# A sandwich of attention and two local-attention layers, four streams: values of the first block in quarters of the array, mask in 64 by 64 pieces, finer steps, all turned probabilities copied by ScalarE

## Chip, cores and metric

The kernel runs on one core of one Trainium2 chip. The metric is the device time of one execution in microseconds (us). The kernel before took 1094.53 us as the median of 3 runs (1092.38 to 1095.14).

## The reference

The input is 16 sequences of 256 tokens with 128 features, all float32. For each sequence, with `norm` the plain layer norm:

```python
x = x + norm(attn(norm(x)))
x = x + norm(ffn(norm(x)))
# attn: 8 query heads of 64, one key and one value head shared by all of them
q, k = l2norm(xn @ Wq) * 4, l2norm(xn @ Wk) * 4
out = softmax(q @ k.T) @ v                    # over all 256 tokens
out = layer_norm(out @ Wout, out_norm_g)
# ffn: two layers, each with 8 heads of 64
q, k, v = split(shift_token(x) @ wqkv)        # half the features come from the token before
q, k = rotary_xpos(l2norm(q) * q_scale, l2norm(k) * k_scale)
# windows of 64 tokens; a query sees its own window up to itself and 64 keys back
sim = where(masked, -max, q * 8 @ k.T)
x = x + (softmax(sim) @ v) @ wo
a, g = split(layer_norm(shift_token(x)) @ w1 + b1)
x = x + (a * gelu(g)) @ w2 + b2
```

## The kernel before

Everything is written by hand for the five engines, with semaphores. Four streams (`s` = 0 to 3) each take one sequence at a time, for four rounds (`k`), 16 items in all. A stream has its own SBUF buffers and two PSUM banks of 512 float32 each, `BK[:, 0, :]` and `BK[:, 1, :]`. For every engine a generator `parts(s, k)` yields the item's steps in program order: `attention_block`, then for each of two layers `layer_attention(l)` and `layer_ffn(l)`, then `last_norm`. Between two `yield`s a step is not divided. `run_streams` writes the steps of the four streams one after another in the order that the string `TURNS[engine]` gives, one digit for the stream of each step. So the order on each engine is a fixed table, and an engine whose next step waits does not go past it.

A tile is 128 tokens (`t` = 0, 1). The matmul operands are float32, and each float32 matmul is two MATMUL instructions with two LDWEIGHTS; a transpose is one.

**First block** (`attention_block`). TensorE makes q for both tiles (L833, L836) and k and v (L831). ScalarE squares (L394, L401), VectorE sums them (L591) and takes the larger of sum and floor (L593), GpSimd raises to the power -1/2 (L339), VectorE multiplies (L600). After the transposes (L798) each pair of heads (`c` = 0 to 3) goes through: scores as keys by queries (L856, 64 rows of the array by 128 columns), exponentials on ScalarE (L416, 128x512), and then the values:

```python
ins = pe.matmul(BK[:, 0, to:to + DH + 1],
                pa[s][:, c % 2, e, b, cols(t)],
                vone[s][:, b, :], start=(b == 0), stop=(b == TILES - 1))
```

This is L866: the probabilities are held in the array (128 by 128) and the values with a column of ones pass through (65 columns). The result has a sum beside each head; VectorE takes reciprocals (L615) and multiplies (L616). The next pair's scores wait for that (`ao_sb`). After four pairs the normed heads in `o` are transposed (L798 on `tb`, 8 transposes) and ScalarE copies them (L422) for the output projection (L816 with `wout_s`).

**Layers** (`layer_attention`). For each tile, q and k of 512 columns each fill both banks (L878), ScalarE squares all 1024 columns in one instruction (L444), VectorE makes the rotary products in `rotary_products` (L657 of 1024 columns, L663 twice of 512) and the sums in `squared_norms` (L669 of 1024 columns, then L670 against the floor), GpSimd adds the products (L350, 1024 columns) and raises to the power (L354), VectorE multiplies (L678, 1024 columns). After the transposes and copies (L457), `masked(t)` writes the mask into both banks with a bfloat16 matmul of the identity (L897, twice 512 columns), and the scores are added to it: tile 0 with all 128 queries (L925, 64 rows by 128 columns of the array), tile 1 by windows of 64 queries (L936, 64 by 64). Then come the negated maximum (L685), the exponentials with their sums (L466, four of 128 columns for each of two `e`), reciprocals (L690), the multiplication on GpSimd (L361), and the transposes of the probabilities (L952). Of these, the even half is copied by ScalarE (L479) and the odd half by VectorE (L720). The values are L969 and L979 (128 rows by 64 columns), ScalarE copies the result (L484), and the output projection is L816 with `wo_s`. `layer_ffn` has a norm, L1009, the gelu (L497, with its own activation table, so table loads come where it alternates with the exponentials), L751 and L1022.

## Time and profile before

| | |
|---|---|
| median of the runs | 1094.53 us |
| the profiled execution's own time | 1094.92 us |
| its span | 1093.1 us |
| TensorE (PE) busy | 1001.0 us |
| VectorE (DVE) busy | 815.3 us |
| ScalarE (ACT) busy | 721.1 us |
| GpSimd (POOL) busy | 626.0 us |
| mean granted TensorE clock | 0.984 |

The span is the time from the first to the last instruction on the core. Busy is the time in which at least one instruction of an engine runs, so matmuls that run together are counted once: a group's busy time divided by its count is the pace, and the mean duration of one can be longer.

### The profile page before, as it was taken

What the parts mean: (1) busy time and instruction counts of PE and PEld (TensorE: products, weight loads), DVE (VectorE), ACT (ScalarE), POOL (GpSimd) and SP (SyncE); (2) the same over time, 40 slices, a digit from 0 to 9 for tenths busy, and PEclk for the clock granted to TensorE, in tenths of its full rate; (3) what the DMA queues carried; (4) which work ended last, traced back from release to release, by engine and by line L of the source; (5) the groups of instructions that cost most, each with busy time, mean ns of one, the idle gap of its engine ahead of it and who ended that gap; (6) DMA issues with size and microseconds to landing.
All of it is one profiled execution on the core that took longest, in us unless ns stands there. A gap on an engine that the chain in (4) does not pass through costs nothing.

```text
span 1093.1 us, 22033 instructions
## 1 busy us (share of the span) xinstructions
PE 1001.0 (92%) x8344; PEld 749.4 (69%) x8344; DVE 815.3 (75%) x2204; ACT 721.1 (66%) x1978; POOL 626.0 (57%) x408
## 2 busy tenths in 40 slices
PE   5988999898999889998999988999899978999887
PEld 3975775567787557666788666667578855667566
DVE  5378789688657987787774878886875578877786
ACT  4436669867654567878864476788776455877783
POOL 5136857766433766678541485686642257675582
PEclk9999999999999999999999999999999998999999
DMA  6000000000000010000000100000000000010000
GB/s 183 2 1 21 25 6 10 21 11 11 1 16 11 20 25 12 11 11 11 16 7 1 30 10 21 11 20 12 10 1 21 1 1 21 1 31 1 11 21 20
DMA packets 16361, 18.45 MB, mean 17 GB/s; under 512 B 4437, under 2 KB 11393, under 8 KB 16257
## 3 DMA queue, kind: packets, MB, share of 16 engines
q1 hardware_dynamic: 16257, 17.06, 5.9%
q8 instruction: 66, 1.08, 0.4%
q14 instruction: 38, 0.31, 0.1%
HBM read 6.56 MB, written 2.10 MB: 8 GB/s over the span
## 4 chain that ended last, share of the span: by engine, by line
PE 55%; DVE 22%; ACT 17%; issue 3%; POOL 2%; DMA 1%; SPq 1%; POOLq 0%; ACTq 0%; DVEq 0%
ACT ta L466 9%; PE ps L866 8%; PE ps L878 8%; PE ps L798 6%; PE ps L1009 5%; PE ps L856 5%; PE ps L816 4%; PE ps L952 4%; DVE ta L678 3%; DVE nmax L685 2%; DVE tb L663 2%; PE ps L936 2%; DVE st L555 2%; DVE ss L669 2%; PE ps L1022 2%
## 5 line engine op out<-in xcount | busy, mean ns | idle before, releaser
L466 ACT ACTIVATE ta<-ps,nmax 128x128 f32<-128x128 f32 x512 | 180.4, 381 | 55.6 <-DVE nmax L685 55.2
L330 POOL TENSOR_TENSOR rstd<-arg,halfpow 128x2 f32<-128x2 f32 x96 | 73.0, 760 | 229.3 <-DVE arg L564 138.0
L361 POOL TENSOR_TENSOR ta<-ta,rsm 128x512 f32<-128x512 f32 x128 | 149.0, 1173 | 93.8 <-DVE rsm L690 93.5
L354 POOL TENSOR_TENSOR rn<-ss,halfpow 128x16 f32<-128x16 f32 x64 | 195.7, 3059 | 7.3 <-DVE ss L670 5.5
L878 PE MATMUL ps<-wqkv_s,xT 128*128 128x512 f32 x384 | 188.6, 618 | 8.0 <-DVE tb L663 5.4
L350 POOL TENSOR_TENSOR ta<-ta,tb 128x1024 f32<-128x1024 f32 x64 | 152.6, 2384 | 69.5 <-DVE tb L663 69.5
L866 PEld LDWEIGHTS ps<-vone,ta 128*128 128x128 f32 x1024 | 122.9, 194 | 16.9 <-ACT ta L416 9.5
L866 PE MATMUL ps<-vone,ta 128*128 128x65 f32 x1024 | 125.9, 275 | 4.3 <-ACT ta L416 4.2
L878 PEld LDWEIGHTS ps<-wqkv_s,xT 128*128 128x128 f32 x384 | 68.0, 194 | 70.3 <-issue 54.0
L798 PE MATMUL ps<-ident,ta 128*128 128x128 f32 x672 | 97.3, 281 | 20.2 <-DVE ta L678 17.7
L416 ACT ACTIVATE ta<-ps 128x512 f32<-128x512 f32 x128 | 71.7, 606 | 62.7 <-PE ps L856 62.6
L466 ACT ACTIVATION_READ_ACCUMULATOR ta<-ps,nmax 128x1 f32 x512 | 112.8, 220 | 0.0
L685 DVE TENSOR_REDUCE nmax<-ps 128x4 f32<-128x512 f32 x128 | 84.3, 684 | 31.7 <-PE ps L925 16.3
L798 PEld LDWEIGHTS ps<-ident,ta 128*128 128x128 f32 x672 | 76.6, 145 | 43.1 <-DVE ta L678 32.9
L1009 PE MATMUL ps<-xT,w_s 128*128 128x256 f32 (+1 forms) x384 | 99.9, 386 | 1.6 <-ACT xT L491 1.4
L657 DVE TENSOR_TENSOR ta<-ps,tab 128x1024 f32<-128x1024 f32 x64 | 78.1, 1220 | 27.7 <-ACT tc L444 27.5
L444 ACT ACTIVATE tc<-ps 128x1024 f32<-128x1024 f32 x64 | 66.5, 1039 | 42.7 <-PE ps L878 26.4
L339 POOL TENSOR_TENSOR rn<-ss,halfpow 128x9 f32<-128x9 f32 x32 | 57.2, 1799 | 63.4 <-DVE ss L593 63.2
L952 PE MATMUL ps<-ident,ta 128*128 128x128 f32 x512 | 78.4, 283 | 8.6 <-ACT ta L466 7.8
L678 DVE TENSOR_TENSOR ta<-ta,rn 128x1024 f32<-128x1024 f32 x64 | 82.0, 1281 | 0.0
L663 DVE TENSOR_TENSOR tb<-ps,tab 128x512 f32<-128x512 f32 x128 | 81.8, 680 | 0.0
L952 PEld LDWEIGHTS ps<-ident,ta 128*128 128x128 f32 x512 | 58.7, 144 | 31.7 <-ACT ta L466 18.5
(109 smaller groups left out, 2002.0 us busy)
## 6 DMA issues: line engine op xcount, KB each, us to landing
tb<-tb SPq DMA_DIRECT2D x64, 128.0 KB, 2.3
xin<-in_L_attn_x_dram SPq DMA_DIRECT2D x16, 128.0 KB, 2.1
out_dram<-x SPq DMA_DIRECT2D x16, 128.0 KB, 1.8
wqkv_s<-in_L_ffn_wqkv_dram SPq DMA_DIRECT2D x2, 768.0 KB, 8.0
w_raw<-in_L_ffn_w_dram SPq DMA_DIRECT2D x1, 682.0 KB
wo_s<-in_L_ffn_wo_dram SPq DMA_DIRECT2D x1, 512.0 KB, 9.7
wq_s<-in_L_attn_Wq_dram SPq DMA_DIRECT2D x1, 256.0 KB, 2.9
wout_s<-in_L_attn_Wout_dram SPq DMA_DIRECT2D x1, 256.0 KB, 3.4
```

The costliest lines, as they stand in the source:

```text
L350: pool.tensor_tensor(t1[s][:, t, :], t1[s][:, t, :], t2[s][:, t, :], ALU.add).then_inc(qk_rot[s], 1)
L354: pool.tensor_tensor(rn[s][:, t, :], ss[s][:, t, :], halfpow[:, 0:2 * HEADS], ALU.pow).then_inc(rn_ready[s], 1)
L361: pool.tensor_tensor(probs, probs, rsm[s][:, t, e, :].unsqueeze(2).broadcast_to([P, PAIRS, P]), ALU.mult).then_inc(pn_ready[s], 1)
L466: ins = act.activation(pb[s][:, t, e, c, :], BK[:, e, cols(c)], ACT.Exp, bias=nmax[s][:, t, e, c:c + 1], accum_out=psm[s][:, t, e, c:c + 1])
L663: ins = dve.tensor_tensor(t2[s][:, t, part * INNER:(part + 1) * INNER] .rearrange("p (h b d) -> p h b d", b=2, d=DH // 2), turned, sn, ALU ...
L678: dve.tensor_tensor(by_head(qk[s][:, t, :]), by_head(t1[s][:, t, :]), rn[s][:, t, :].unsqueeze(2).broadcast_to([P, 2 * HEADS, DH]), ALU.mu ...
L685: dve.tensor_reduce(nmax[s][:, t, e, :], BK[:, e, :].rearrange("p (c n) -> p c n", c=PAIRS), AX_X, ALU.max, negate=True).then_inc(mx_ready ...
L798: ins = pe.transpose(dst[:, cols(c)], src[:, cols(c)], ident[:, :])
L866: ins = pe.matmul(BK[:, 0, to:to + DH + 1], pa[s][:, c % 2, e, b, cols(t)], vone[s][:, b, :], start=(b == 0), stop=(b == TILES - 1))
L878: return pe.matmul(BK[:, bank, :], shifted(t), wqkv_s[l][:, part * INNER:(part + 1) * INNER], start=True, stop=True)
L952: ins = pe.transpose(BK[:, bank, cols(c)], pb[s][:, t, e, c, :], ident[:, :])
L1009: ins = pe.matmul(BK[0:n, c % 2, part * TOK:(part + 1) * TOK], w1_s[l][:, part * HID + c0:part * HID + c0 + n], xT[s][:, 1:TOK + 1], start ...
```

## The change

**First block.** The values are now held in the array, 32 of their 64 columns at a time, and the probabilities of 256 queries pass through. `four_heads(g)` takes the four heads of two pairs at once: head `n` writes PSUM rows 32n to 32n + 31, which is a column quarter of the array. There are three turns (`a`): the values' first and second 32 columns, and 32 columns of ones, which give the sums, 32 times repeated. The heads come out already transposed, so `o` and its 8 transposes are gone. In their place, for each `g`, ScalarE copies the sums and the heads, TensorE transposes the sums (2 transposes), VectorE takes reciprocals, ScalarE writes them 32 times repeated, TensorE transposes those (2), and VectorE multiplies the heads by them. The rows of `wout_s` are loaded in four pieces in the order that this needs. The scores of pairs 1 and 3 wait only for the exponentials of the pair before; those of pair 2 wait for the heads of `g` = 0.

**Mask.** The mask is written as four matmuls for each tile, 64 rows by 64 columns of the array and 512 columns each, one for each window and bank. The scores of both tiles are now 64 by 64 pieces.

**Finer steps.** In the layers q and k are separate parts: one projection to a step, squares of 512 columns, rotary products, sums, GpSimd additions and norms each for one part. The exponentials of one `e` are two steps of two. The floor is kept beside the sums in `ss` and `ss1`, and a TENSOR_REDUCE takes the larger into `sm`.

**Copies.** Both halves of the turned probabilities are copied by ScalarE, one after the other; VectorE's copy is gone. All five strings of `TURNS` are new; they are not in the diff below, nor are renamed signals, the buffers, and the splitting of projections, squares, norms and exponentials.

```diff
-    i, j = np.arange(TOK).reshape(TILES, P, 1), np.arange(P).reshape(1, 1, P)
-    first_key = np.where(i < P, 0, i // WINDOW * WINDOW - WINDOW)
-    j = j + first_key
+
+    i, j = np.arange(P).reshape(2, WINDOW, 1), np.arange(P).reshape(1, 1, P)
     mask = np.where((i < j) | (i > j + WINDOW), NEG, 0.0).astype(np.float32)
+    mask = np.concatenate([mask, mask], axis=1)
...
-            load(wout_s[:, :, :], Wout.rearrange("(c p) n -> p c n", p=P), s_lr)
+            for g in range(2):
+                for a in range(2):
+                    load(wout_s[:, g, a, :], Wout.rearrange("(g h a d) n -> g a h d n", g=2, h=PAIRS, a=2)[g, a], s_lr)
...
-                        yield
-                        pool.wait_ge(qk_t[s], qk_t.at(k, j))
-                        pool.tensor_tensor(t1[s][:, t, :], t1[s][:, t, :], t2[s][:, t, :],
-                                           ALU.add).then_inc(qk_rot[s], 1)
+                        for part in range(2):
+                            yield
+                            pool.wait_ge(qk_t[s], qk_t.at(k, part_at(l, t, part)))
+                            this = slice(part * INNER, (part + 1) * INNER)
+                            pool.tensor_tensor(t1[s][:, t, this], t1[s][:, t, this], t2[s][:, t, this],
...
-                    for t in range(TILES):
-                        yield
-                        act.wait_ge(oT_ps[s], oT_ps.at(k, t))
-                        act.activation(oT[s][:, :, cols(t)], BK[:, 1 - t, :].rearrange("p (c n) -> p c n", c=PAIRS),
-                                       copy).then_inc(oT_sb[s], 1)
+                        if c % 2:
+                            yield
+                            act.wait_ge(ao_ps[s], ao_ps.at(k, 3 * (c // 2)))
+                            act.activation(sums[s], BK[:, 1, 0:TOK], copy).then_inc(su_sb[s], 1)
+                            act.activation(oT[s][:, c - 1:c + 1, :], BK[:, 0, :].rearrange("p (a n) -> p a n", a=2),
+                                           copy).then_inc(su_sb[s], 1)
+                            yield
+                            act.wait_ge(ao_sb[s], ao_sb.at(k, c - 1))
+                            act.activation(repeated[s], rsm[s][:, :, c // 2, :].unsqueeze(3).broadcast_to(
+                                [P, TILES, PAIRS, 32]), copy).then_inc(su_sb[s], 1)
...
-                        yield
-                        act.wait_ge(pT_ps[s], pT_ps.at(k, 2 * j))
-                        act.activation(pT[s][:, 0, :, :], BK[:, t, :].rearrange("p (c n) -> p c n", c=PAIRS),
-                                       copy).then_inc(pT_act[s], 1)
-                        yield
-                        act.wait_ge(oT_ps[s], oT_ps.at(k, TILES + j))
+                        for e in range(2):
+                            yield
+                            act.wait_ge(pT_ps[s], pT_ps.at(k, 2 * j + e))
+                            bank = (e + t) % 2
+                            act.activation(pT[s][:, e, :, :], BK[:, bank, :].rearrange("p (c n) -> p c n", c=PAIRS),
+                                           copy).then_inc(av_act[s], 1)
...
+                    for g in range(2):
+                        yield
+                        dve.wait_ge(ao_ps[s], ao_ps.at(k, 3 * g + 1))
+                        turned = BK[:, 1, TOK:2 * TOK].rearrange("p (t h n) -> p t h n", t=TILES, h=PAIRS)
+                        dve.reciprocal(rsm[s][:, :, g, :], turned[:, :, :, 0]).then_inc(ao_sb[s], 1)
+                        yield
+                        dve.wait_ge(ao_ps[s], ao_ps.at(k, 3 * g + 2))
+                        dve.wait_ge(su_sb[s], su_sb.at(k, 3 * g + 1))
+                        heads = oT[s][:, 2 * g:2 * g + 2, :]
+                        dve.tensor_tensor(heads, heads, BK[:, 1, 0:TOK].unsqueeze(1).broadcast_to([P, 2, TOK]),
+                                          ALU.mult).then_inc(ao_sb[s], 1)
...
-                    def rotary_products(t):
+                    def rotary_products(t, part):
...
+                    def squared_norms(t, part):
+                        here = slice(part * HEADS, (part + 1) * HEADS)
+                        sums = dve.tensor_reduce(ss[s][:, t, here, 0],
+                                                 by_head(sq[s][:, part * INNER:(part + 1) * INNER]), AX_X, ALU.add)
+                        if part == 0:
+                            sums.then_inc(own[s], 1)
+                            links[0] += 1
+                            return
+                        link(sums)
+                        dve.tensor_reduce(sm[s][:, t, :], ss[s][:, t, :, :], AX_X, ALU.max).then_inc(ss_ready[s], 1)
...
-                    for t in range(TILES):
-                        j = l * TILES + t
-                        yield
-                        dve.wait_ge(pT_ps[s], pT_ps.at(k, 2 * j + 1))
-                        dve.tensor_copy(pT[s][:, 1, :, :],
-                                        BK[:, 1 - t, :].rearrange("p (c n) -> p c n", c=PAIRS)).then_inc(pT_dve[s], 1)
...
+                def four_heads(g):
+
+                    pe.wait_ge(p_sb[s], p_sb.at(k, 4 * g + 3))
+                    for a in range(3):
+                        to = BK[:, 0, a * TOK:(a + 1) * TOK] if a < 2 else BK[:, 1, 0:TOK]
+                        for b in range(TILES):
+                            held = v1[s][:, b, 32 * a:32 * a + 32] if a < 2 else ones[:, :]
+                            for n in range(PAIRS):
+                                ins = pe.matmul(to[32 * n:32 * n + 32, :], held,
+                                                pa[s][:, n // 2, n % 2, b, :],
+                                                start=(b == 0), stop=(b == TILES - 1))
+                    ins.then_inc(ao_ps[s], 1)
...
-                        for e in range(2):
-                            yield
-                            pe.wait_ge(p_sb[s], p_sb.at(k, 2 * c + e))
+                        if c % 2:
+                            yield
+                            four_heads(c // 2)
+                            yield
+                            pe.wait_ge(su_sb[s], su_sb.at(k, 3 * (c // 2)))
                             for t in range(TILES):
-                                to = (2 * t + e) * P
-                                for b in range(TILES):
-                                    ins = pe.matmul(BK[:, 0, to:to + DH + 1],
-                                                    pa[s][:, c % 2, e, b, cols(t)],
-                                                    vone[s][:, b, :], start=(b == 0), stop=(b == TILES - 1))
-                        ins.then_inc(ao_ps[s], 1)
-                    yield
-                    pe.wait_ge(ao_sb[s], ao_sb.at(k, PAIRS - 1))
-                    for t in range(TILES):
-                        transposes(BK[:, 1 - t, :], o[s][:, t, :]).then_inc(oT_ps[s], 1)
-                    yield from out_projection(0, wout_s, 1)
+                                ins = pe.transpose(BK[:, 1, TOK + t * P:TOK + (t + 1) * P], sums[s][:, cols(t)],
+                                                   ident[:, :])
+                            ins.then_inc(ao_ps[s], 1)
+                            yield
+                            pe.wait_ge(su_sb[s], su_sb.at(k, 3 * (c // 2) + 2))
+                            for t in range(TILES):
+                                ins = pe.transpose(BK[:, 1, cols(t)], repeated[s][:, t, :, :].rearrange("p h n -> p (h n)"), ident[:, :])
+                            ins.then_inc(ao_ps[s], 1)
...
-                            pe.matmul(BK[:, e, :].rearrange("p (c n) -> p c n", c=PAIRS), identb[:, :],
-                                      maskb[:, t, :].unsqueeze(1).broadcast_to([P, PAIRS, P]),
-                                      start=True, stop=False)
+                            for w in range(2):
+                                first = 0 if t == 0 and w == 0 else 1
+                                pe.matmul(BK[half(w), e, :].rearrange("p (c n) -> p c n", c=PAIRS),
+                                          identw[half(e), :],
+                                          maskb[half(e), first, :].unsqueeze(1).broadcast_to([WINDOW, PAIRS, P]),
+                                          start=True, stop=False)
+
+                    def scores(t):
+                        masked(t)
+                        for c in range(PAIRS):
+                            for w in range(2):
+                                for e in range(2):
+                                    q0 = t * P + w * WINDOW
+                                    k0 = t * q0 - t * WINDOW
+                                    ins = pe.matmul(BK[half(w), e, cols(c)], qT[s][half(e), c, q0:q0 + WINDOW],
+                                                    kT[s][half(e), c, k0:k0 + P],
+                                                    start=False, stop=(c == PAIRS - 1))
+                                    if c == PAIRS - 1 and w:
+                                        ins.then_inc(s_ps[s], 1)
 
```

**The order on TensorE in the first block, first round.** The digit behind a tile is the stream, `ta` holds the probabilities, `qT` and `kT` queries and keys. Before, rows of streams 0 to 2:

```order
L856 MATMUL ps1<-qT1,kT1 128x256 [waits a_pair_out_normed1]
L856 MATMUL ps1<-qT1,kT1 128x256 x3
L856 MATMUL ps0<-qT0,kT0 128x256 [waits a_pair_out_normed0]
L856 MATMUL ps0<-qT0,kT0 128x256 x3
L866 MATMUL ps1<-vone1,ta1 128x65 [waits probs_ready1]
L866 MATMUL ps1<-vone1,ta1 128x65 x3
L866 MATMUL ps0<-vone0,ta0 128x65 [waits probs_ready0]
L866 MATMUL ps0<-vone0,ta0 128x65 x3
L866 MATMUL ps0<-vone0,ta0 128x65 [waits probs_ready0]
L866 MATMUL ps0<-vone0,ta0 128x65 x3
L798 MATMUL ps3<-ident,ta3 128x128 [waits qk_normed3]
L798 MATMUL ps3<-ident,ta3 128x128 x3
```

With the change, where the same two streams come to their values:

```order
L897 MATMUL ps2<-qT2,kT2 128x256 [waits qkT_in_sbuf2]
L897 MATMUL ps2<-qT2,kT2 128x256 x3
L854 MATMUL ps1<-ta1,v1_1 32x256 [waits probs_ready1]
L854 MATMUL ps1<-ta1,v1_1 32x256 x15
L854 MATMUL ps1<-ta1,ones 32x256 x8
L854 MATMUL ps0<-ta0,v1_0 32x256 [waits probs_ready0]
L854 MATMUL ps0<-ta0,v1_0 32x256 x15
L854 MATMUL ps0<-ta0,ones 32x256 x8
L897 MATMUL ps2<-qT2,kT2 128x256 [waits probs_ready2]
L897 MATMUL ps2<-qT2,kT2 128x256 x3
L907 MATMUL ps1<-ident,tc1 128x128 [waits sums_heads_or_repeated_inverses_in_sbuf1]
L907 MATMUL ps1<-ident,tc1 128x128
```

Before, a stream came back after each pair's eight values (two steps of four), with another stream's between them; now it comes once for 24 in one step, and then twice for two transposes.

**The order on TensorE at the mask of stream 0, first layer.** Before:

```order
L798 MATMUL ps0<-ident,ta0 128x128 [waits v_in_sbuf0,qk_normed0]
L798 MATMUL ps0<-ident,ta0 128x128 x3
L798 MATMUL ps0<-ident,ta0 128x128 [waits v_in_sbuf0,qk_normed0]
L798 MATMUL ps0<-ident,ta0 128x128 x3
L897 MATMUL ps0<-maskb,identb 128x512 [waits bf16_constants_ready,qkT_in_sbuf0]
L897 MATMUL ps0<-maskb,identb 128x512
L925 MATMUL ps0<-kT0,qT0 128x128 x8
L878 MATMUL ps1<-wqkv_s,xT1 128x512 [waits rotary_products_ready1]
L878 MATMUL ps1<-wqkv_s,xT1 128x512
```

With the change:

```order
L821 MATMUL ps0<-ident,ta0 128x128 [waits v_in_sbuf0,qk_normed0]
L821 MATMUL ps0<-ident,ta0 128x128 x3
L821 MATMUL ps0<-ident,ta0 128x128 [waits v_in_sbuf0,qk_normed0]
L821 MATMUL ps0<-ident,ta0 128x128 x3
L842 MATMUL ps2<-wout_s,qT2 128x128 [waits inverse_sums_or_normed_heads2,first_output_weights_rotary_and_mask_loaded]
L842 MATMUL ps2<-wout_s,qT2 128x128 x3
L940 MATMUL ps0<-maskb,identw 64x512 [waits bf16_constants_ready,qkT_in_sbuf0]
L940 MATMUL ps0<-maskb,identw 64x512 x3
L952 MATMUL ps0<-kT0,qT0 64x128 x16
```

Two mask matmuls became four, and the eight scores of tile 0 became sixteen; they stand at the same place in the stream, behind the transposes of q and k.

**The order on ScalarE in the layers**, where stream 0 has its turned probabilities (`tc0`). Before:

```order
L479 ACTIVATE tc0<-ps0 128x512 [waits probsT_in_psum0]
L444 ACTIVATE tc2<-ps2 128x1024 [waits qkv_in_psum2]
L484 ACTIVATE qT0<-ps0 128x8x64 [waits oT_in_psum0]
L457 ACTIVATE qT1<-ps1 128x4x128 [waits qkT_in_psum1]
L457 ACTIVATE kT1<-ps1 128x4x128 [waits qkT_in_psum1]
L479 ACTIVATE tc0<-ps0 128x512 [waits probsT_in_psum0]
L416 ACTIVATE ta3<-ps3 128x512 [waits scores_in_psum3]
L466 ACTIVATE ta1,psm1<-ps1,nmax1 128x128 [waits negated_max_ready1]
L466 ACTIVATE ta1,psm1<-ps1,nmax1 128x128 x3
L484 ACTIVATE qT0<-ps0 128x8x64 [waits oT_in_psum0]
```

With the change:

```order
L462 ACTIVATE tc2<-ps2 128x512 [waits qkv_in_psum2]
L500 ACTIVATE tc0<-ps0 128x512 [waits probsT_in_psum0]
L462 ACTIVATE tc2<-ps2 128x512 [waits qkv_in_psum2]
L500 ACTIVATE tc0<-ps0 128x512 [waits probsT_in_psum0]
L505 ACTIVATE qT0<-ps0 128x8x64 [waits oT_in_psum0]
L500 ACTIVATE tc0<-ps0 128x512 [waits probsT_in_psum0] x2
L462 ACTIVATE tc2<-ps2 128x512 [waits norms_squared_ready2,qkv_in_psum2]
L505 ACTIVATE qT0<-ps0 128x8x64 [waits oT_in_psum0]
L462 ACTIVATE tc2<-ps2 128x512 [waits qkv_in_psum2]
L474 ACTIVATE qT1<-ps1 128x4x128 [waits qkT_in_psum1]
```

Four copies stand where two stood, and the squares of stream 2 (`tc2`) are four instructions of 512 columns in place of two of 1024, with copies of stream 0 between them.

## Rows read from the trace of the kernel before

**Rows 1.** Busy time of each engine, the page's first part, the whole span.

```profile
PE 1001.0 (92%) x8344; PEld 749.4 (69%) x8344; DVE 815.3 (75%) x2204; ACT 721.1 (66%) x1978; POOL 626.0 (57%) x408
```

**Rows 2.** Stretches, first blocks then layers: us; busy PE, PEld, DVE, ACT, POOL; clock; DMA.

```profile
20.00:70.00 50.00, 48.82 (x384) 41.62 (x383) 25.90 (x88) 26.52 (x57) 12.34 (x9) 1.00 0.04 8
290.00:345.00 55.00, 54.94 (x433) 47.80 (x430) 32.37 (x134) 28.90 (x57) 12.75 (x12) 1.00 0.04 13
822.00:875.00 53.00, 52.79 (x415) 45.03 (x414) 28.58 (x100) 26.68 (x55) 14.23 (x11) 1.00 0.03 11
70.00:290.00 220.00, 200.82 (x1715) 146.38 (x1716) 174.78 (x455) 152.08 (x439) 146.88 (x86) 0.98 0.05 13
605.00:822.00 217.00, 200.73 (x1719) 144.47 (x1718) 175.55 (x460) 158.18 (x447) 144.86 (x87) 1.00 0.06 15
```

**Rows 3.** The chain that ended last, the page's fourth part.

```profile
PE 55%; DVE 22%; ACT 17%; issue 3%; POOL 2%; DMA 1%; SPq 1%; POOLq 0%; ACTq 0%; DVEq 0%
```

**Rows 4.** TensorE by line and form: busy us, mean ns, idle before.

```profile
L866 PE MATMUL ps<-vone,ta 128*128 128x65 f32 x1024 | 125.9, 275 | 4.3 <-ACT ta L416 4.2
L1009 PE MATMUL ps<-xT,w_s 128*128 128x256 f32 x256 | 67.2, 388 | 1.4 <-ACT xT L491 1.4
L816 PE MATMUL ps<-wo_s,qT 128*128 128x128 f32 x512 | 67.3, 279 | 2.1 <-ACT qT L484 2.1
L936 PE MATMUL ps<-kT,qT 64*64 64x128 f32 x1024 | 37.1, 285 | 0.0
L925 PE MATMUL ps<-kT,qT 64*128 64x128 f32 x512 | 37.2, 285 | 0.0
L969 PE MATMUL ps<-tc,tb 128*64 128x128 f32 x512 | 35.0, 278 | 7.3 <-DVE tc L720 5.0 <-ACT tc L479 2.3
L897 PE MATMUL ps<-maskb,identb 128*128 128x512 bf16 x128 | 39.4, 390 | 10.7 <-ACT kT L457 10.1
L798 PE MATMUL ps<-ident,tb 128*128 128x128 f32 x128 | 16.8, 275 | 0.0
L798 PE MATMUL ps<-ident,y 128*128 128x128 f32 x96 | 20.7, 299 | 12.8 <-DVE y L568 12.6
```

**Rows 5.** TensorE in order of time, 230.5 to 232.5 us: start, us, what.

```profile
230.66 0.60 PE L897 MATMUL ps<-maskb,identb 128*128 128x512 bf16 x2
231.19 1.16 PE L925 MATMUL ps<-kT,qT 64*128 64x128 f32 x16
```

**Rows 6.** VectorE by line and form.

```profile
L663 DVE TENSOR_TENSOR tb<-ps,tab 128x512 f32<-128x512 f32 x128 | 81.8, 680 | 0.0
L657 DVE TENSOR_TENSOR ta<-ps,tab 128x1024 f32<-128x1024 f32 x64 | 78.1, 1220 | 27.7 <-ACT tc L444 27.5
L669 DVE TENSOR_REDUCE ss<-tc 128x16 f32<-128x1024 f32 x64 | 77.1, 1205 | 0.0
L720 DVE COPY tc<-ps 128x512 f32<-128x512 f32 x64 | 43.9, 686 | 20.5 <-PE ps L952 20.0
L670 DVE TENSOR_TENSOR ss<-ss,floor 128x16 f32<-128x16 f32 x64 | 28.6, 447 | 2.2
L690 DVE RECIPROCAL rsm<-psm 128x4 f32<-128x4 f32 x128 | 21.1, 171 | 34.2 <-ACT ta L466 33.9
```

**Rows 7.** ScalarE by line and form.

```profile
L444 ACT ACTIVATE tc<-ps 128x1024 f32<-128x1024 f32 x64 | 66.5, 1039 | 42.7 <-PE ps L878 26.4 <-DVE ss L670 16.0
L479 ACT ACTIVATE tc<-ps 128x512 f32<-128x512 f32 x64 | 39.3, 618 | 8.2 <-PE ps L952 8.1
L491 ACT ACTIVATE xT<-ps 128x256 f32<-128x256 f32 x32 | 12.5, 395 | 6.6 <-PE ps L798 6.4
L497 ACT ACT_TABLE_LOAD x36 | 46.2, 1283 | 0.6
```

**Rows 8.** GpSimd by line and form.

```profile
L354 POOL TENSOR_TENSOR rn<-ss,halfpow 128x16 f32<-128x16 f32 x64 | 195.7, 3059 | 7.3 <-DVE ss L670 5.5
L350 POOL TENSOR_TENSOR ta<-ta,tb 128x1024 f32<-128x1024 f32 x64 | 152.6, 2384 | 69.5 <-DVE tb L663 69.5
```

311 lines of the change are left out of this document (152 added, 159 removed).

## Prediction, made before the changed kernel was run

> **What bounds the kernel now.** I read four views. The first is the busy time of each engine over the whole span [rows 1]: TensorE (PE) runs for 1001.0 of 1093.1 us, VectorE for 815.3, ScalarE for 721.1, GpSimd for 626.0. So the most that could come from removing idle time of TensorE is 92 us; everything else has to come out of its 1001. The second view is the busy time by stretch [rows 2]. There are two kinds of stretch. Where the four streams are in their first block (three of the four such stretches are shown), TensorE is busy for 156.6 of 158 us, and no other engine for more than 60%: TensorE alone sets the pace. In the long stretches of the layers it is busy for 91 to 93%, VectorE for about 80%, ScalarE for 69 to 73%: TensorE still is the fullest, but waits about 9% of the time for work of the others. The granted clock is 0.98 to 1.00, so nothing is to be had there. The third view is the chain that ended last [rows 3]: 55% TensorE, 22% VectorE, 17% ScalarE. The fourth is the groups by line and form [rows 4, 6 to 8], from which the prices come. On TensorE I divide busy time by count; the mean of one (275 to 390 ns) holds latency that the next one overlaps.
>
> **Values of the first block.** L866 is 1024 instructions in 125.9 us, 123 ns each [rows 4], although only 65 columns pass through: holding the 128 by 128 probabilities is what costs. The change makes 48 matmuls an item, 2 instructions each, 16 items: 1536 instructions of 256 columns on a quarter of the array's columns. A 256-column instruction on the whole array is 67.2/256 = 262 ns (L1009), so a quarter that runs beside three others costs 262/4 = 66 ns, and one that runs only beside one other 131. How well parts of the array run together is in three rows, against 131 ns of a whole-array instruction of 128 columns (L816): two column halves 68 ns (L969, 1.92 times), two row halves 73 ns (L925), four 64 by 64 pieces 36 ns (L936, 3.6 times) [rows 4]. Nothing here runs four column quarters. By the row of four pieces it would be 262/3.6 = 72, by the column halves 262/3.84 = 68. I take 69: 1536 x 0.069 = 106 us, **20 us less**. The ends are 101 us (66 ns) and 201 us (131 ns).
>
> **Transposes of the first block.** Eight an item stay eight, 128 in all, but now come in twos with a wait before each two. L798 on `tb`, in runs of eight, is 131 ns each; on `y`, in twos, 216 [rows 4]. So 128 x 0.085 = **10 us more**; the ends are 0 and 10.
>
> **Mask.** L897 is 39.4 us for 64 pairs, and the time line shows a pair at 230.66 and its scores from 231.19, 0.53 us after [rows 4, 5]. Four pieces that run together cost by the 3.6 of L936 39.4/128/3.6 = 86 ns each, 256 of them 22 us: **18 us less**. The ends are 20 us less (4 times) and nothing (only two together). The scores of tile 0 go from L925's form to L936's, 512 instructions to 1024, 37.2 us to 37.1 [rows 4]: zero, between -2 and +2.
>
> TensorE in all: -20 + 10 - 18 = 28 us less, 973 us. In the first blocks this is time at face value, and in the layers, where TensorE is the fullest engine, I count it whole too.
>
> **VectorE.** The 64 copies of L720 go, 43.9 us. The comparison with the floor, 447 ns (L670), becomes a reduce of 32 elements, for which the small operation L690 at 171 ns is nearest: -17.7. The products, sums and norms, split in two, pay their fixed part again: two of 680 for one of 1220, 0.14 us, 192 times: +27 [rows 6]. In the first block two normalisations of 512 columns replace four of 256, which is a few us less. Together about -40, from 815 to 775.
>
> **ScalarE.** 64 more copies of 512 columns at 618 ns: +40. Squares in two of 618 for one of 1039: +13. In the first block 64 new instructions of 256 elements at 395 ns: +25. The order has 64 table loads where it had 72, at 1283 ns: -10. Together +67, from 721 to 788 us, 74% of the time that I forecast [rows 7]. It stays under TensorE. Weighed by their shares of the chain [rows 3], +67 x 0.17 = +11 and -40 x 0.22 = -9 cancel; I count neither.
>
> **The chain of a tile in the layers.** Before, squares 1.04, products 1.22 + 2 x 0.68, GpSimd's sum 2.38, its power 3.06: 9.06 us to the norms, since the sum stands ahead of the power on GpSimd and ends at 6.0, after the squared norms (L669, L670) at 5.3. With parts: squares of q 0.62, its two products to 1.98, those of k to 3.34, GpSimd's additions (half of 2.38 each) from 1.98 and 3.34, the last done at 4.53; the squared norms, two of 0.6 and one of 0.17, at 4.72; the power ends at 7.78 [rows 6 to 8]. That is 1.28 less. Against it the odd turned probabilities now wait behind the even ones on ScalarE, +0.62. Net 0.66 for each of 4 tiles of an item, 2.6 us for an item, 10.6 over the four rounds. This is an end and not a mean: it is worth this much only where TensorE has nothing else to do. But the steps are also shorter for whoever queues behind them, a bonus that no row prices. I take **11 us less idle**, between 25 less and 15 more.
>
> **The chain of the first block.** For each `g` there is now copy 0.40, transposes, reciprocal 0.17, copy 0.40, transposes, multiplication 0.68, some 2.4 us, where there were two pairs of 0.6. That is 2.5 us an item more. In rounds 2 to 4 the other streams' matmuls cover it, as TensorE is full there [rows 2]; if that cover were gone it would be 10 us. In round 1 nothing but first blocks runs, and I count **2.5 us more**. The output weights in four loads and the other loads of the start are off the path: those weights are first waited for at the output projection, behind the whole first block of a stream.
>
> **Sum.** The profiled execution took 1094.92 us (span 1093.1), 0.4 above the median of the runs, which makes no difference. 1094.9 - 28 - 11 + 2.5 = **1058 us**.
>
> **Rivals.** (a) *The quarters do not run four together.* Each has its own 128 rows of moving data, and the trace shows four streams only where each has 64 rows (L936). If only two run at a time, values cost 201 us in place of 106, and the end is 1058 + 95 = 1153, slower. The gain is gone when one instruction costs over 69 + 36.5/1.536 = 93 ns. Against it speaks that the column halves of L969 lose only 4%. (b) *The second doubling is worth less than the first.* If four quarters run as 3.2 and not as 3.8, one costs 82 ns and values 126 us, no gain there: 1078. The Trainium skill, page "TensorE: Matmul & The Clock Gate", section "Measured speedup vs the span model", has three column tiles of 32 at 2.38 times one, that is 0.79 of each, and by it I estimate a quarter at 83 ns and the sum at 1079; L969 at 0.96 of each speaks for the better figure, and no row here shows three or four column tiles. (c) *ScalarE takes the gain.* It gets 67 us of work, in fixed order, and in the layers each exponential step stands behind copies; streams then wait for it where they waited for VectorE. Then the saving on TensorE counts by its share of the chain only, 0.55 x 28 = 15, and +11 and -9 stand: 1082, and 1095 if the chain gets no shorter and the four copies collide with the exponentials. For it speaks ScalarE's 17% of the chain [rows 3]; against it, that 74% busy is no more than VectorE has now [rows 1]. (d) *The finer steps bring more.* If a third of the 92 us of idle goes, it ends at 1058 - 20 = 1038, and with the quarters at 66 ns at 1033. (e) *The steps are cut but the order leaves TensorE as idle as now*: 1069, inside the forecast's spread.
>
> **How the numbers follow.** Forecast with its spread (1045 to 1072): 0.50. (b): 0.11. (c): 0.13, of which 0.03 within 0.3% and 0.02 slower. (d): 0.18. (a): 0.06. Something unpriced that undoes it all: 0.02. 0.3% is 3.3 us, about what a measurement of this kernel can tell from no change. Faster by over 0.3%: 0.50 + 0.11 + 0.08 + 0.18 = 0.87. Within 0.3%: 0.03 of (c) and half of the unpriced case, 0.04. Slower: 0.06 + 0.02 and the other half, 0.09. The range leaves out (a) and the ends of (c) and (d): 1030 to 1090.
>
> **What would show it.** The group of the quarters' values: 1536 instructions in about 106 us of TensorE (101 to 112 right, 125 is (b), 200 is (a)). The mask group near 22 us. TensorE busy near 973, VectorE near 775, ScalarE near 788 with some 64 table loads. TensorE still at 99% in the first blocks and 91 to 93% in the layers. The transposes in twos near 210 ns each. If TensorE's busy time falls as said but the span by less than 20 us, the chain will show more of ScalarE's copies and exponentials, and (c) is right. If TensorE's busy share rises over 94%, it is (d).

## The result, and the profile after

The changed kernel takes 1026.8 us (median, 1025.4 to 1027.2) beside 1094.8 for the kernel before: a ratio of 0.938, 95% interval 0.935 to 0.940. That is 68 us less. The forecast was 36.5 less, in a range from 1030 to 1090, so the sign was right and the size was not.

The first and fourth parts of the page, of the changed kernel (busy time of each engine over a span of 1024.9 us; the chain that ended last):

```profile
PE 948.1 (93%) x9496; PEld 671.1 (65%) x9496; DVE 766.8 (75%) x2268; ACT 765.4 (75%) x2163; POOL 620.3 (61%) x479
...
PE 65%; ACT 18%; DVE 13%; issue 2%; POOL 1%; DMA 0%; SPq 0%; POOLq 0%; DVEq 0%; ACTq 0%
```

Beside [rows 1] TensorE is busy 52.9 us less (28 were forecast) and idle 76.8 us in place of 92.1, 15.3 less (8.5 were forecast, 11 off and 2.5 on). The two add up to the 68. In the chain [rows 3] VectorE's share fell from 22% to 13%, while ScalarE's, though it is busy 44 us longer, rose by one point only.

Groups of the changed kernel by line and form (busy us, mean ns | idle before):

```profile
L919 PE MATMUL ps<-wqkv_s,xT 128*128 128x512 f32 x384 | 201.2, 623 | 10.7 <-ACT xT L453 7.2 <-DVE tb L684 3.1
...
L703 DVE TENSOR_TENSOR ta<-ta,rn 128x512 f32<-128x512 f32 x128 | 94.9, 762 | 0.8 <-POOL rn L367 0.5 <-issue 0.3
...
L952 PE MATMUL ps<-kT,qT 64*64 64x128 f32 x2048 | 68.5, 274 | 0.0
...
L854 PE MATMUL ps<-ta,v 128*32 128x256 f32 x1024 | 61.7, 381 | 1.1 <-ACT ta L429 0.9
...
L854 PE MATMUL ps<-ta,ones 128*32 128x256 f32 x512 | 33.5, 379 | 0.0
...
L940 PE MATMUL ps<-maskb,identw 64*64 64x512 bf16 x256 | 26.5, 404 | 4.0 <-ACT kT L474 3.8
```

And TensorE in order of time in the changed kernel, at one `four_heads` and at one tile's mask (start, us, what, idle before):

```profile
33.92 1.93 PE L854 MATMUL ps<-ta,v 128*32 128x256 f32 x32
35.67 1.05 PE L854 MATMUL ps<-ta,ones 128*32 128x256 f32 x16
36.53 0.83 PE L854 MATMUL ps<-ta,v 128*32 128x256 f32 x12
...
100.85 0.41 PE L940 MATMUL ps<-maskb,identw 64*64 64x512 bf16 x4 [0.69 <-ACT kT L474]
101.09 1.04 PE L952 MATMUL ps<-kT,qT 64*64 64x128 f32 x32
102.06 0.49 PE L842 MATMUL ps<-wout_s,qT 128*128 128x128 f32 x2
```

48 instructions of quarters start in 36.53 - 33.92 = 2.61 us, 54 ns each. The mask takes 0.24 us, where it took 0.53 [rows 5], and the 32 scores 0.97. The table takes it so for the whole trace, from the start of a run of one kind to the start of the next kind, which leaves the tail of each run out (us). The first two columns hold the idle time with which such a stretch can end, too; the last two leave it out.

| kind | before | after | before, idle out | after, idle out |
|---|---|---|---|---|
| values | 122.0 | 88.0 | 117.6 | 86.2 |
| masks | 35.0 | 15.5 | 35.0 | 15.5 |
| scores of the layers | 76.1 | 66.0 | 70.5 | 63.6 |
| projections of the layers | 188.2 | 194.5 | 177.8 | 182.2 |
| transposes of the first block | 14.6 | 21.1 | 14.6 | 17.3 |

The last two columns make up about 51 of the 52.9 us by which TensorE's busy time fell.

### The profile page after: what moved, and what is told of

It is laid out like the page before. It is cut to its first block, busy times and chain, and to the rows that moved or that the text cites. A ratio compares the mean times of both kernels' runs of the same rounds, so it can differ in the third digit from the quotient of the medians.

```text
span 1024.9 us, 24661 instructions
## 1 busy us (share of the span) xinstructions
PE 948.1 (93%) x9496; PEld 671.1 (65%) x9496; DVE 766.8 (75%) x2268; ACT 765.4 (75%) x2163; POOL 620.3 (61%) x479
## 4 chain that ended last, share of the span: by engine, by line
PE 65%; ACT 18%; DVE 13%; issue 2%; POOL 1%; DMA 0%; SPq 0%; POOLq 0%; DVEq 0%; ACTq 0%
PE ps L919 12%; PE ps L854 7%; PE ps L821 7%; ACT ta L485 7%; PE ps L842 6%; PE ps L1051 6%; PE ps L897 5%; PE ps L995 4%; PE ps L952 3%; PE ps L1064 3%; PE ps L1021 3%; PE ps L1011 2%; DVE nmax L710 2%; DVE ta L681 2%; DVE tb L684 2%
## 5 line engine op out<-in xcount | busy, mean ns | idle before, releaser
L919 PE MATMUL ps<-wqkv_s,xT 128*128 128x512 f32 x384 | 201.2, 623 | 10.7 <-ACT xT L453 7.2
L363 POOL TENSOR_TENSOR ta<-ta,tb 128x512 f32<-128x512 f32 x128 | 165.8, 1307 | 55.5 <-DVE tb L684 55.1
L367 POOL TENSOR_TENSOR rn<-sm,halfpow 128x16 f32<-128x16 f32 x64 | 190.5, 2980 | 3.4 <-DVE sm L696 2.5
L374 POOL TENSOR_TENSOR ta<-ta,rsm 128x512 f32<-128x512 f32 x128 | 139.7, 1101 | 59.2 <-DVE rsm L715 58.9
L681 DVE TENSOR_TENSOR ta<-ps,tab 128x512 f32<-128x512 f32 x128 | 87.8, 686 | 30.0 <-ACT tc L462 29.6
L821 PE MATMUL ps<-ident,ta 128*128 128x128 f32 x672 | 98.8, 278 | 9.9 <-DVE ta L703 7.1
L821 PEld LDWEIGHTS ps<-ident,ta 128*128 128x128 f32 x672 | 77.5, 142 | 36.8 <-DVE ta L703 15.5
L462 ACT ACTIVATE tc<-ps 128x512 f32<-128x512 f32 x128 | 76.3, 610 | 28.8 <-PE ps L919 16.1
L703 DVE TENSOR_TENSOR ta<-ta,rn 128x512 f32<-128x512 f32 x128 | 94.9, 762 | 0.8 <-POOL rn L367 0.5
L350 POOL TENSOR_TENSOR rn<-sm,halfpow 128x9 f32<-128x9 f32 x32 | 57.4, 1802 | 49.6 <-DVE sm L614 49.2
L689 DVE TENSOR_REDUCE ss<-tc 128x8 f32<-128x512 f32 x128 | 83.1, 673 | 0.0
L1051 PEld LDWEIGHTS ps<-xT,w_s 128*128 128x128 f32 (+1 forms) x384 | 64.1, 180 | 25.7 <-issue 7.9
```

Of the source, the lines that this page charges most:

```text
L363: pool.tensor_tensor(t1[s][:, t, this], t1[s][:, t, this], t2[s][:, t, this], ALU.add).then_inc(qk_rot[s], 1)
L367: pool.tensor_tensor(rn[s][:, t, :], sm[s][:, t, :], halfpow[:, 0:2 * HEADS], ALU.pow).then_inc(rn_ready[s], 1)
L374: pool.tensor_tensor(probs, probs, rsm[s][:, t, e, :].unsqueeze(2).broadcast_to([P, PAIRS, P]), ALU.mult).then_inc(pn_ready[s], 1)
L681: dve.tensor_tensor(t1[s][:, t, this].rearrange("p (h d) -> p h d", d=DH), heads, cs, ALU.mult)
L703: dve.tensor_tensor(by_head(qk[s][:, t, this]), by_head(t1[s][:, t, this]), rn[s][:, t, part * HEADS:(part + 1) * HEADS].unsqueeze(2).broa ...
L821: ins = pe.transpose(dst[:, cols(c)], src[:, cols(c)], ident[:, :])
```

## Experiments

Each ran on one chip together with the kernel before; ratios are to that. In the diffs `...` marks what is left out.

**1. How many quarters run at once.** Two other orders of the same 1536 instructions.

```diff
-                    for a in range(3):
-                        for b in range(TILES):
-                            for n in range(PAIRS):
+                    for n in range(PAIRS):
+                        for a in range(3):
+                            for b in range(TILES):
```

The other has, around the same instruction:

```diff
+                    for m in range(2):
+                        for a, b, n in [(a, b, n) for a in range(3) for b in range(TILES) for n in (2 * m, 2 * m + 1)]:
```

> The changed kernel with the same 24 matmuls of four_heads in another order: all six of one quarter of the array, then all six of the next. If the 54 ns of an instruction come from four quarters running together, and this needs neighbours in the queue to be of different quarters, one instruction costs about 213 ns (four times 54) and the kernel takes 1536 x 0.16 = 245 us more, about 1270 us. If TensorE finds work of other quarters further back in its queue by itself, or the pace has another reason (a load of 32 columns is shorter than one of 128): within 20 us of the changed kernel.

> The changed kernel, with the first block's 1536 value multiplications ordered so that only two different quarters follow one another in turn (all of quarters 0 and 1, then all of 2 and 3), not four. The multiplications start every 161 ns where the same quarter follows itself and every 54 ns where four take turns. Theory A (the pace is that of one quarter over the number of quarters taking turns, on the path in full): 80 ns each, 1536 x 26 ns = 40 us more, 1062 to 1072. Theory B (two quarters gain less than half, the rival of the prediction with no gain of the second doubling, 116 ns): 1536 x 62 ns = 95 us more, 1110 to 1125.

One at a time: 1180.6 us, ratio 1.082 (1.080 to 1.085), 154 more than the changed kernel, with TensorE 154.7 us longer busy. Two in turn: 1068.5, ratio 0.979 (0.976 to 0.981), 42 more, with TensorE 43 us longer busy. The start of one such step, with one quarter at a time and then with two in turn:

```profile
33.77 1.91 PE L854 MATMUL ps<-ta,v 128*32 128x256 f32 x8
35.52 0.38 PE L854 MATMUL ps<-ta,ones 128*32 128x256 f32 x1
35.52 0.40 PE L854 MATMUL ps<-ta,v 128*32 128x256 f32 x1
```

```profile
33.73 1.92 PE L853 MATMUL ps<-ta,v 128*32 128x256 f32 x16
35.48 0.39 PE L853 MATMUL ps<-ta,ones 128*32 128x256 f32 x2
35.49 0.41 PE L853 MATMUL ps<-ta,v 128*32 128x256 f32 x2
```

In the same 1.75 us 8 instructions start, or 16, or 32 in the changed kernel (33.92 to 35.67 above): 219, 109 and 55 ns each. So instructions of different quarters that follow one another start together, and each such group takes what one alone takes. Over the whole trace the mean is lower for one and two, 161 and 88 ns (57 for four), since the last instructions of a quarter, those with the ones, start beside the first of the next quarter, as the last two lines of each view show. In this the rival of e4 was partly right, and so one at a time was cheaper than the 1270 us that I had expected. Two in turn came out in the range of theory A. It keeps 26 of the change's 68 us.

**2. The mask in the changed kernel, mask and scores in the kernel before.**

```diff
 # changed kernel with the whole-array mask of before
-for w in range(2): ... pe.matmul(BK[half(w), e, :] ..., identw[half(e), :], maskb[half(e), first, :] ...)
+pe.matmul(BK[:, e, :] ..., identb[:, :], maskb[:, t, :] ...)
 # kernel before with the mask in pieces: the same two lines the other way round,
 # and the scores of tile 0 in 64 by 64 pieces too
```

> The changed kernel with the mask written as before: two bfloat16 matmuls of 128 by 128 and 512 columns for each tile, nothing else touched. Theory A (every part of the change that takes time off TensorE is worth, in full, the time from its first start to the start of what follows): a pair of masks took 0.53 us from its first start to that of the scores, four pieces take 0.24 us, and there are 64 of them, so this is 19 us slower than the changed kernel, about 1046 us. Theory B (the surplus over my forecast came from the finer steps and the new order, and TensorE's savings are partly absorbed by waits): 5 to 10 us slower, 1032 to 1037 us.

> The kernel before with only the masks and all scores as 64 by 64 pieces, old order. Theory A: 19 us for the masks and up to 10 us for the scores of both tiles, which the start to start times say (76 us to 66 us), so 1066 to 1076 us. Theory B: the old order leaves TensorE to wait in the layers anyway, at most 10 us come through, 1085 to 1092 us.

In the changed kernel the mask's pieces are worth 7 to 11 us (1033.9, ratio 0.948, 0.945 to 0.951), near theory B's figure. TensorE is busy 960.0 us there, 11.9 more, so most of its time came through. In the kernel before mask and scores together bring 9 to 10 us (1081.5, ratio 0.991, 0.988 to 0.994), although TensorE is busy 21 us less (980.1): not quite half becomes time, the rest waiting. How much of a saving in the layers comes through is thus another number in another kernel and order.

**3. ScalarE's copies alone.** The kernel before, its order kept, with both halves of the turned probabilities copied by ScalarE, in one step that waits for both halves (in the change they are two steps).

```diff
-dve.tensor_copy(pT[s][:, 1, :, :], BK[:, 1 - t, :] ...)
+act.activation(pT[s][:, 1, :, :], BK[:, 1 - t, :] ..., copy)
```

> The kernel before with only VectorE's copy of the odd turned probabilities given to ScalarE, in the same step as the even copy; order otherwise as before. My forecast took this as worth nothing, since 44 us less on VectorE and 40 us more on ScalarE cancel by their shares of the chain: 1090 to 1098 us. Theory C (it is the relief of VectorE that shortened the waits): 1080 us or less. Rival (it costs by itself, as ScalarE's fixed order then holds other streams up while it waits for the second half; it pays only with an order made for it): 1105 to 1115 us.

1123.5 us, ratio 1.029 (1.026 to 1.032): 33 us slower, beyond even the rival's range, with VectorE busy 781.9 us and ScalarE 755.1. By the shares of the chain I had let the two moves cancel. They do not: in an order that was laid for VectorE's copy they cost nearly as much as the whole forecast gain.

**4. Orders of my own, first try.** I wrote a replay of the program (each engine takes its steps in order, with the durations of the trace, and waits for the signals) and let a search change `TURNS` to shorten it.

> The kernel before, every instruction and wait the same, only the five strings of TURNS are new: found by a search that moves single steps and replays the program with the paces of the instructions in the traces. Theory D (an order is worth as much as the work: the surplus of the change over my forecast is its new order): at least 25 us faster than before, 1065 us or less. Theory E (the order of before was as good as its steps allow, and only finer steps make a better one possible): within 10 us of before, 1080 to 1100 us.

> The changed kernel with only TURNS new, from the same search. Theory D: another 25 us or more can be had from the order, 1000 us or less. Theory E: its order is already fitted, 1020 to 1035 us. TensorE's busy time stays at about 948 us in both, so only idle time (77 us) can go.

> The kernel before with only the quarters for the first block's values (four_heads, the two transposes with copies, reciprocals and multiplications, the weights' rows), layers as before; since the steps of the first block are others, the order is from the same search as that of before with a new order, which is what it has to be compared with. Theory A (TensorE's time counts in full): values 34 us less from start to start, transposes 6 more, so 28 us faster than before with the new order. My forecast's price: 20 less and 10 more, 10 us faster. Rival: the longer chain of the first block eats it, within 5 us.

> The changed kernel with the first block's values as before, all else of the change kept, order from the same search, to be compared with the changed kernel with a new order. Theory A: 28 us slower than that one. My forecast's price: 10 us slower. Rival: within 5 us.

My theory that the given orders could be bettered so fell, and theory E did not allow for a loss either: 1153.4 for the kernel before (ratio 1.057, 1.053 to 1.060), 1060.6 for the changed one (0.972, 0.969 to 0.975), 1144.3 for before with quarters (1.049, 1.045 to 1.052), 1094.6 for after without them (1.002, 1.000 to 1.004). The last two were meant for pairs. With the layers of before the quarters bring 9 us (1153.4 to 1144.3, TensorE busy 18.9 less), near the 10 of my forecast's price; with those of the change they bring 34 (1094.6 to 1060.6, TensorE busy 34.8 less), more than theory A's 28.

The traces show what the searched orders made worse. VectorE with the same instructions, in the first of them:

```profile
L678 DVE TENSOR_TENSOR ta<-ta,rn 128x1024 f32<-128x1024 f32 x64 | 90.7, 1417 | 0.3 <-POOL rn L354 0.2
...
L670 DVE TENSOR_TENSOR ss<-ss,floor 128x16 f32<-128x16 f32 x64 | 46.1, 720 | 2.2
```

The floor takes 720 ns on average where it took 447 [rows 6]. And the 447 was already no price of the operation. Its durations in the trace of the kernel before, and then VectorE and GpSimd in order of time around one of them:

```profile
L670 DVE TENSOR_TENSOR ss<-ss,floor x64: 174/176/2395, 75.4 to 1045.2; 128x16 f32<-128x16 f32 x64
```

```profile
219.16 1.21 DVE L669 TENSOR_REDUCE ss<-tc 128x16 f32<-128x1024 f32 x1
220.41 0.91 DVE L670 TENSOR_TENSOR ss<-ss,floor 128x16 f32<-128x16 f32 x1
...
218.93 2.36 POOL L350 TENSOR_TENSOR ta<-ta,tb 128x1024 f32<-128x1024 f32 x1 [0.52 <-DVE tb L663]
221.40 2.91 POOL L354 TENSOR_TENSOR rn<-ss,halfpow 128x16 f32<-128x16 f32 x1
```

The smallest and the median (174 and 176 ns) are the operation; this one lasted until GpSimd's addition ended (218.93 + 2.36 = 221.29, and 220.41 + 0.91 = 221.32). Of the 64, 24 began during an addition of L350. None of these ended before that addition did, and 20 took over 200 ns; 27 began with GpSimd idle, and none took over 177. The reduce next to it (L669), which reads one tensor from SBUF, ran through the same addition at its usual 1.21. It goes the other way as well: an addition of L350 takes 2.35 us, and the two that began during a norm of VectorE (L678) took 3.27 and 3.34. The Trainium skill, page "SBUF — State Buffer", section "SBUF: two separate sides", says that a VectorE operation with two SBUF inputs and a GpSimd operation hold a shared port pair by turns, each for its whole length. The trace agrees for additions and multiplications: of 8 norms that began during a multiplication (L361) the longest took 2.02 us, where 1.21 is usual. GpSimd's powers (L354, 2.9 us) are different. The floor began 13 times during one and was 174 to 177 ns in 12 of them. The thirteenth is the longest of all, 2395 ns, and what held it was the addition behind the power:

```profile
366.71 2.40 DVE L670 TENSOR_TENSOR ss<-ss,floor 128x16 f32<-128x16 f32 x1
```

```profile
363.85 2.91 POOL L354 TENSOR_TENSOR rn<-ss,halfpow 128x16 f32<-128x16 f32 x1
366.73 2.35 POOL L350 TENSOR_TENSOR ta<-ta,tb 128x1024 f32<-128x1024 f32 x1
```

The power does wait for VectorE: the nine that began during a norm (L678) took 3.8 to 3.9 us. And two SBUF operands are not the only case: of 96 small TENSOR_SCALAR on `mv` (L564, L628), which read one tensor, five took 0.11 to 2.2 us more than their usual 0.17.

What VectorE's and GpSimd's operations took beyond the median of their line and form, summed over the trace where it is more than 30 ns: 29 and 35 us in the kernel before, 17 and 20 in the changed one, 76 and 39 in the first of my orders.

**5. The floor alone, both ways.** The orders stay.

```diff
 # kernel before, with the floor kept beside the sums
-dve.tensor_tensor(ss[s][:, t, :], ss[s][:, t, :], floor ..., ALU.max)
+dve.tensor_reduce(sm[s][:, t, :], sl[s][:, t, :, :], AX_X, ALU.max)
 # changed kernel
-dve.tensor_reduce(sm[s][:, t, :], ss[s][:, t, :, :], AX_X, ALU.max)
+dve.tensor_tensor(sm[s][:, t, :], ss[s][:, t, :, 0], ss[s][:, t, :, 1], ALU.max)
```

> The kernel before in its own order; only the floor under the layers' 64 rows of squared norms is taken by a reduction over pairs of columns (one SBUF source, as the change does it) instead of the maximum of two SBUF tensors (447 ns on average before, 174 at the least). Theory A (VectorE's two-source operations are held up while GpSimd adds or multiplies, and those of the floor stand on the path that sets the end): the floor takes 170 to 200 ns each, VectorE is busy about 17 us less, and the time falls by 6 to 18 us, to 1075 to 1087. Theory B (VectorE was waiting for nothing but itself there, the norms have slack behind GpSimd's adds): VectorE's busy time falls as much and the time by less than 3 us. If the mean of the floor does not fall by 200 ns, the hold-up is not what made it long.

> The changed kernel in its own order; only the floor under the layers' 64 rows of squared norms is again the maximum of two SBUF tensors, instead of the reduction (186 ns). Theory A (held up by GpSimd, on the path): the mean rises to 250 to 450 ns, VectorE is busy 5 to 17 us longer, and the time rises by 3 to 12 us, to 1030 to 1039. Theory B: the time stays within 2 us of the changed kernel's 1026.8.

The floor of the kernel before as a reduce, and that of the changed kernel as a two-source operation:

```profile
L673 DVE TENSOR_REDUCE sm<-sl 128x16 f32<-128x32 f32 x64 | 11.9, 186 | 2.2
```

```profile
L696 DVE TENSOR_TENSOR sm<-ss 128x16 f32<-128x16 f32 x64 | 25.0, 391 | 2.2
```

The kernel before gains 4 us (1087.3, ratio 0.995, 0.993 to 0.997), a small gain, though the interval leaves out no change at all; the changed kernel loses: 1033.6, ratio 0.945 (0.942 to 0.947) where it had 0.938, so 3 to 12 us. The mean fell and rose as the hold-up would have it, and part of it was on the path. My range for the first (6 to 18) was too high: 15 of 17 us left VectorE's busy time, and 4 became time.

**6. The finer handoffs.** The changed kernel, the same instructions and the same order, but who takes over a half waits for both halves. Three of the six waits:

```diff
-pool.wait_ge(qk_t[s], qk_t.at(k, part_at(l, t, part)))
+pool.wait_ge(qk_t[s], qk_t.at(k, part_at(l, t, 1)))
...
-dve.wait_ge(qk_rot[s], qk_rot.at(k, part_at(l, t, part)))
+dve.wait_ge(qk_rot[s], qk_rot.at(k, part_at(l, t, 1)))
...
-pe.wait_ge(qk_n[s], qk_n.at(k, turned_at(l, t, part)))
+pe.wait_ge(qk_n[s], qk_n.at(k, turned_at(l, t, 1)))
```

> The changed kernel, the same instructions in the same orders; but the consumers of the layers' halves (query part and key part) wait for both halves as before the change: GpSimd's first add for both products, VectorE's first norm for both adds, TensorE's first turning for both norms, VectorE's first product for both squares, ScalarE's copy for both adds, the second tile's projection for both products. Theory A (the finer steps are worth what the prediction gave them, 8.5 us of TensorE's idle time): 1033 to 1042. Theory B (they are worth more: most of the 15 us that TensorE's idle time fell, and more in an order laid for them): 1045 to 1075. Theory C (with eight streams in turn something else of another stream always fills the wait, the halves are worth nothing): 1025 to 1030.

1167.3 us, ratio 1.069 (1.066 to 1.072): 140 slower than the changed kernel, and beyond all three theories (theory C speaks of eight streams; there are four). Groups of this kernel:

```profile
L919 PE MATMUL ps<-wqkv_s,xT 128*128 128x512 f32 x384 | 216.1, 662 | 61.3 <-DVE tb L684 53.3
L363 POOL TENSOR_TENSOR ta<-ta,tb 128x512 f32<-128x512 f32 x128 | 165.7, 1309 | 149.3 <-DVE tb L684 149.1
```

TensorE stands 53 us before the second tile's projection, waiting for VectorE's products, where the changed kernel had 3 us, and 54 us before the transposes of q and k (L821), waiting for the norms, where it had 7. Its idle time is 102 us more in all. The rest is busy time, 38 us more (986.5), for the same instructions at a mean granted clock of 0.956 in place of 0.985. My reading is that in a fixed order a step that comes one part late holds up the streams behind it. Whether the 140 belong to the handoffs or to an order that no longer fits is the next experiment's question.

**7. Orders by a better search.** The replay now lets VectorE's operations with two SBUF operands and GpSimd's additions and multiplications run only one at a time. By my notes, which no run here shows, it so gives 1137, 1060, 1129 and 1089 for the four orders of experiment 4 (measured 1153, 1061, 1144, 1095), where without this rule it gave 1042, 983, 1028 and 997. Then the same search for each set of instructions:

> The changed kernel's instructions in a new order of mine, found by a search on a replay of the program that now lets VectorE's two-operand operations in SBUF and GpSimd's additions and multiplications run only one at a time. Theory A (the mutual hold-up was all that the first search lacked): VectorE is busy 760 to 785 us again (808 in the first new order), and the time is 980 to 1015, below the changed kernel's 1026.8. Theory B (the replay lacks something else too): over 1030, with VectorE's busy time as low as in A.

> The kernel before's instructions in an order found by the same search. Theory A (the hold-up is what the search lacked): VectorE is busy 780 to 820 us (863 in the first new order), the time 1030 to 1075, below the kernel before's 1093 and 50 us or more below the first new order's 1153. The replay gives 1044. Theory B: over 1090.

> The changed kernel with the first block's values as in the kernel before (no quarters), in an order by the same search; everything else as e13. Theory A (TensorE's time in the first block counts one to one): 25 to 36 us over e13. Theory B (in an order laid for it, other streams' work fills TensorE and the 34 us are half hidden): 8 to 20 us over e13; the replay gives 10.

> The changed kernel with the coarse handoffs of e12, in an order by the same search. Theory A (the 140 us of e12 were an order that no longer fitted; the handoffs themselves are worth little): 10 to 30 us over e13, 995 to 1045. Theory B (the finer handoffs themselves are worth most of it): 1080 or more.

> The changed kernel with the odd halves of the turned probabilities copied by VectorE again (64 copies of 512 columns), in an order by the same search as e13 (1021.4). VectorE busy about 44 us more than 764, ScalarE 39 less than 760. Theory A (ScalarE's copies relieve the engine that is held up by GpSimd, and pay in an order laid for them): 8 to 30 us over e13, 1029 to 1052; the replay gives 13. Theory B (the move cancels, as the prediction had it): within 5 us of e13. Theory C (it costs in any order, as alone in the old order): 5 us or more below e13.

> The changed kernel's instructions, in its given order after a short search with the same replay, which moved a step by one place on average; the replay falls from 1057 (measured 1027) to 1002. Theory A (the replay is off by the same amount for neighbouring orders): 1000 to 1018. Theory B (what the search finds is mostly the replay's own error, as where it promised 978 and 1021 came): 1018 to 1035.

| instructions | order as given | order by the search |
|---|---|---|
| before | 1094.8 | 1085.1, ratio 0.994 (0.991 to 0.998) |
| changed | 1026.8 | 1021.4, ratio 0.936 (0.934 to 0.938) |
| changed, without quarters | | 1029.7, ratio 0.943 (0.941 to 0.945) |
| changed, coarse handoffs | 1167.3 | 1046.3, ratio 0.959 (0.956 to 0.962) |
| changed, odd copies by VectorE | | 1032.1, ratio 0.944 (0.942 to 0.947) |

VectorE is busy 810.3 and 763.7 us in the first two, as in the given orders and not 863.0 and 808.3 as in the first try, and both times are well below those of the first try. This fits the hold-up being what the first search lacked. The replay still promised some 40 us more than each of these gave (978 for the changed kernel, 1044 for before), so something else is missing from it: both times landed between theory A and theory B. For the quarters theory B was right, for the handoffs theory A, and for the copies theory A.

Orders of the same making put the change's instructions at 1085.1 - 1021.4 = 64 us, nearly the whole 68. In such an order the quarters are worth 8 us, not 34, though TensorE is busy 23 us less with them (948.4 for 971.3); and the handoffs are worth 25, not 140. ScalarE's copies, 33 us dear in the old order, gain 9 to 11 in this one, with the sign turned round. That ScalarE's work is free of the hold-up would explain it, but that is argued and not shown.

No search was run twice for the same instructions, so how far two of its orders differ by luck is not known, and the next run shows that an order alone can move the time by 16 us. The 8 and the 9 to 11 are not clear of that, the 25 is a little over it, and the 64 and the fall from 140 are well over it.

The last run (e18) took the given order and moved each step by about one place, as the replay liked it: from 1057 us, 30 over the 1026.8 measured, to 1002. It came to 1042.6, ratio 0.954 (0.951 to 0.956), 16 slower than the given order. The 55 us that the replay promised here, 5%, were its own error, as theory B had it, and even beyond its range. Only e13 is as fast as the given order, or a little faster: 1021.4 for 1026.8, with intervals that touch.

## Why the prediction missed

It named parts that did bring time, and sized several of them wrong. By its own steps, with the idle time left out of TensorE's terms as in the table's last two columns:

**What bounds the kernel: right for the given order.** In the first blocks TensorE's time came back one to one there: 154.7 us more of it made 154 us more, 43 made 42 (experiment 1). In searched orders it came back whole once (34.8 and 34) and in part twice (18.9 and 9, 22.9 and 8), so "time at face value" is no rule for every order.

**Values, -20: the step that failed most.** They gave 31 (117.6 to 86.2). Even by busy time the group of quarters is at 95.2 us (61.7 and 33.5), below the 101 to 112 that were to show it right. The price of a quarter, 69 ns, came from L1009's 262 ns for 256 columns, busy time over count [rows 4]. That group comes in short runs, and each run's busy time ends with a tail that the next group overlaps; so busy time over count is the pace only where runs are long. By the starts those instructions follow one another every 217 ns (median), and a quarter of that is 54, which is what the timeline shows. The four quarters do run fully together, so rivals (a) and (b) did not come; even my lower end of 66 ns was too high. By the 83 ns that I had estimated from the Trainium skill, page "TensorE: Matmul & The Clock Gate", section "Measured speedup vs the span model", it would have been farther off; the measurement, 54 to 57, decides. In pairs of searched orders the quarters gave 9, 34 and 8 us of time: in the given order their share of the 68 was not measured alone.

**Mask and scores, -18 and 0.** TensorE saved 19.5 on masks, near the forecast, and 7 on scores, which I had at nothing. Here another step failed too, "I count it whole": in the kernel before 9 to 10 of 21 us of busy time became time, in the changed one 7 to 11 of 12 (experiment 2).

**Transposes in twos, +10:** 2.7 of TensorE's time, and 3.7 of idle time between them and what follows. The layers' projections, which I had at nothing, take 4.4 more. Against the forecast's 973 us, TensorE's busy time is 25 us lower: 11 by the values, 7 by the scores, 7 by the transposes, some 4 by the masks and groups that I did not price, less 4 for the projections.

**VectorE, -40, held to be off the path: the size nearly right (48.5), the place wrong.** The 17.7 us of the floor were not its work but GpSimd's additions holding it. The trace of before had said so: a minimum of 174 beside a mean of 447. Its chain has pieces of the floor of up to 2.4 us. The change halves the additions and makes the floor a reduce that is never held; the hold-ups fell from 64 to 37 us over both engines. The floor alone was worth 4 us in the kernel before and about 7 in the changed one.

**ScalarE, +67: measured +44.** I had added up durations, and ScalarE's instructions overlap: the sum of their durations is 907 us before and 983 after, 76 more, where the busy time rose by 44. That its move and VectorE's cancel did not hold in the old order (33 us slower), and perhaps not in one laid for it either (9 to 11 us faster). A share of the chain prices a small, even change of an engine; it does not price a step that moves from one fixed queue into another.

**The chain of a tile, 11 us less idle.** Idle time of TensorE fell by 15.3 where 8.5 net were forecast. The handoffs by themselves are worth 25 us in an order laid for them, so the bonus "that no row prices" is there; how much of the 15.3 it is in the given order was not measured.

973 - 948 = 25 us of busy time and 7 of idle make up the 32 by which the forecast missed. So the miss is mostly in TensorE's prices, those of values above all, and less in the finer steps. Rival (d), the finer steps bring more, ended nearest of all (1038 and 1033), but partly by luck: it wanted some 30 us of idle time to go and a busy share over 94%, and 15.3 went and the share is 92.5%. Rival (c), ScalarE takes the gain, did not come; its 1082 also leaves out the -11 and +2.5 of the forecast, with which it is 1073. What each part of the 25 is worth in time can't be added up from single experiments, since each is worth something else in another order; that stays open.

## What to carry to other kernels

Price a packed TensorE instruction from start to start within a long run, and not as busy time over count of a group in short runs. Where an operation's mean is far over its median, look for what holds it before taking the mean for its price, and look at VectorE's two-source operations beside GpSimd's. An order fixed by hand or by search belongs to one set of instructions and waits: an edit tried in an order made for something else can come out several times too large (140 for 25 us) or with another sign.
